# One language-model block: the squared relu's high part written by ScalarE instead of cast by VectorE

## The diff under test

ACT now squares the relu twice: first to bf16 into `g_hi`, then to fp32 into `act_g`. DVE's cast is gone. POOL's subtraction waits for the second square instead of the cast. PE still waits for `g_hi`'s semaphore, which now comes from ACT.

```diff
             def low_part(n, t, j):
-                pool.wait_ge(g_hi_ready, n * HC + t + 1)
+                pool.wait_ge(g_ready, n * HC + t + 1)
                 pool.tensor_tensor(g_lo[:, j % GR, :], act_g[:, j % GR, :], g_hi[:, j % GR, :], ALU.subtract).then_inc(g_lo_ready, 1)
...
             def square(n, t):
                 act.wait_ge(relu_ready, n * HC + t + 1)
+                act.activation(g_hi[:, t % GR, :], relu_z[:, t % ZR, :], ACT.Square).then_inc(g_hi_ready, 1)
                 act.activation(act_g[:, t % GR, :], relu_z[:, t % ZR, :], ACT.Square).then_inc(g_ready, 1)
...
-            def high_part(n, t):
-                dve.wait_ge(g_ready, n * HC + t + 1)
-                dve.tensor_scalar(g_hi[:, t % GR, :], act_g[:, t % GR, :], 1.0, None, ALU.mult).then_inc(g_hi_ready, 1)
-
...
-            for t in range(FRONT):
-                high_part(0, t)
...
-                    if more or t < TILES:
-                        high_part(n, t)
```

## What the kernel has to compute

```python
for s in SHRINKS:                     # 16 trial scales
    deq = clip(round(wb / (base * s)), -15, 15) * base * s
    err = sum((deq - wb) ** 2)        # keep the scale with the least error
...
h = maximum(turbo_linear(x, w_fc), 0.0)      # 512 -> 2048
return turbo_linear(h * h, w_proj)           # 2048 -> 512
```

## The kernel as it stood

| what | us |
|---|---|
| median of 3 executions | 1721.19 (1720.74 to 1721.32) |
| the profiled execution | 1720.52 |
| span of its profile | 1718.7 |
| PE busy | 1521.0 (88%) |
| DVE busy | 1278.3 (74%) |
| ACT busy | 1036.2 (60%) |
| POOL busy | 815.1 (47%) |

### Its profile

One profiled execution on the slowest core, in us unless ns is written; L12 is line 12 of the kernel. 1 busy time (PEld: TensorE's weight loads), 2 busy tenths in 40 slices (PEclk: granted clock), 3 DMA queues, 4 the chain that ended last, 5 costly groups with the idle time before them and its releaser, 6 DMA issues.

```text
span 1718.7 us, 20463 instructions
## 1 busy us (share of the span) xinstructions
PE 1521.0 (88%) x6524; PEld 719.8 (42%) x6524; DVE 1278.3 (74%) x1707; ACT 1036.2 (60%) x1361; POOL 815.1 (47%) x598
## 2 busy tenths in 40 slices
PE   4767768766799999999999999999999999999998
PEld 3334434333344444444444444444444444444443
DVE  4997979979888898888888898889898852322322
ACT  2856666666667585867667676768585833333332
POOL 4567676663344535353536454544545342222222
PEclk8888988888899999999999999999999999999999
DMA  3023222122135344443444344435343444343442
GB/s 111 2 91 116 92 104 77 61 83 86 61 114 181 152 159 159 159 159 145 150 177 159 134 159 159 160 135 189 147 159 147 159 157 157 146 174 151 159 176 99
DMA packets 59105, 230.58 MB, mean 134 GB/s; under 512 B 6192, under 2 KB 23088, under 8 KB 43184
## 3 DMA queue, kind: packets, MB, share of 16 engines
q1 hardware_dynamic: 40688, 212.12, 33.0%
q10 hardware_dynamic: 16320, 15.73, 2.9%
q0 software_dynamic: 2048, 2.10, 0.6%
HBM read 135.43 MB, written 94.50 MB: 134 GB/s over the span
## 4 chain that ended last, share of the span: by engine, by line
PE 61%; DVE 15%; POOL 10%; issue 7%; ACT 4%; DMA 1%; SPq 0%; DVEq 0%; POOLq 0%; ACTq 0%
PE bank L858 10%; PE bank L859 10%; PE bank L862 10%; PE bank L846 5%; PE bank L847 5%; PE bank L848 5%; DVE err L373 3%; PE bank L831 3%; PE bank L830 3%; PE bank L829 3%; POOL w_q L432 2%; DVE q_dif L368 2%; POOL w_clip L427 2%; POOL w_clip L422 2%; PE bank L770 2%
## 5 line engine op out<-in xcount | busy, mean ns | idle before, releaser
L648 POOL TENSOR_TENSOR g_lo<-mix,g_hi 128x512 bf16<-128x512 f32 x256 | 389.6, 1522 | 721.7 <-DVE g_hi L1280 721.7
L1053 ACT ACTIVATE mix<-bank,c_bias 128x512 f32<-128x512 f32 x256 | 175.5, 686 | 385.3 <-PE bank L848 385.3
L858 PE MATMUL bank<-pj_w,g_hi 128*128 128x512 bf16 x1024 | 396.9, 388 | 0.6
L859 PE MATMUL bank<-pj_w,g_hi 128*128 128x512 bf16 x1024 | 396.0, 387 | 0.0
L368 DVE SCALAR_TENSOR_TENSOR q_dif<-q_left,w_norm 128x1024 f32<-128x1024 uint8 x256 | 352.0, 1376 | 4.1
L309 ACT ACTIVATE q_left<-w_norm,q_max 128x1024 uint8<-128x1024 f32 x256 | 289.6, 1139 | 43.5 <-DVE w_norm L360 39.9
L373 DVE TENSOR_REDUCE err<-q_dif 128x16 f32<-128x1024 f32 x256 | 308.2, 1209 | 7.1 <-ACT q_dif L314 7.1
L1280 DVE TENSOR_SCALAR g_hi<-mix 128x512 bf16<-128x512 f32 x256 | 125.3, 489 | 246.5 <-ACT mix L1058 245.2
L314 ACT ACTIVATE q_dif<-q_dif,neg_top 128x1024 f32<-128x1024 f32 x256 | 291.2, 1137 | 8.9 <-DVE q_dif L368 8.9
L862 PE MATMUL bank<-pj_w,g_lo 128*128 128x512 bf16 x1024 | 295.1, 380 | 0.0
L1287 DVE SCALAR_TENSOR_TENSOR res<-bank,res 128x512 f32<-128x512 f32 x256 | 174.1, 741 | 57.0 <-PE bank L862 57.0
(11 more groups left out here) (160 smaller groups left out, 2026.3 us busy)
## 6 DMA issues: line engine op xcount, KB each, us to landing
acc_dram<-res SPq DMA_DIRECT2D x62, 1026.0 KB, 5.4
res<-acc_dram SPq DMA_DIRECT2D x62, 1026.0 KB, 5.3
x_sb<-x_dram SPq DMA_DIRECT2D x62, 768.0 KB, 6.3
out<-res SPq DMA_DIRECT2D x16, 1024.0 KB, 4.3
x_dram<-x_sb SPq DMA_DIRECT2D x16, 768.0 KB, 4.5
w_next<-w_fc ACTq DMA_DIRECT2D x15, 256.0 KB, 3.7
w_next<-w_proj ACTq DMA_DIRECT2D x15, 256.0 KB, 4.3
w_raw<-w_fc ACTq DMA_DIRECT2D x15, 256.0 KB, 2.8
```

Source lines behind the costliest of these rows:

```text
L648: pool.tensor_tensor(g_lo[:, j % GR, :], act_g[:, j % GR, :], g_hi[:, j % GR, :], ALU.subtract).then_inc(g_lo_ready, 1)
L858: pe.matmul(bank[O_BANK + k][:], ghi, w_h, start=(c == 0), stop=False)
L859: pe.matmul(bank[O_BANK + k][:], ghi, w_l, start=False, stop=False)
L1053: act.activation(relu_z[:, t % ZR, :], bank[Z_BANK[t % ZR]][:], ACT.Relu, bias=c_bias[:, par, t % HC:t % HC + 1]).then_inc(relu_ready, 1)
```

## Measured

The kernel now needs 3.3% less time.

The kernel takes 1664.14 us (1663.45 to 1665.18) against 1721.26 us for the one before: a ratio of 0.9668, 95% interval 0.9651 to 0.9684, or 57 us. The profiled execution has a span of 1662.2 us. The forecast was 1686 us with a range that began at 1668.

The account below looks back on a forecast made before the run. PE was taken to bound the MLP, waiting for the quantised unit; a gain of 2.5 to 3.3 us a body, 30 to 40 us over twelve, perhaps a few more from the clock, gave 1686 us, range 1668 to 1714.

Parts of the forecast that it names:

- What bounds the kernel: In the MLP: PE sets the time, nearly every slice full; its wait that counts is for the quantised unit.
- this wait in twelve bodies, 48 us: PE ahead of the transposes of w_q: about 4.05 us of standing a body, some 48 us in all.
- The gain of 2.5 to 3.3 us a body from the chain up to the quantised weights: Chain up to w_q in each quantising body: shortening it gains 2.5 to 3.3 us, 30 to 40 us over twelve.
- `w_scaled` starting four us earlier: On POOL: g_lo can run around 1057 us and w_scaled around 1058.3 instead of 1062.38; not all of it arrives.
- POOL no longer waiting 1.29 us for a cast behind DVE's additions: On POOL, at later g_lo tiles: they no longer wait for DVE either; no separate size given.
- Contention between POOL and DVE: On POOL: its work may stretch while DVE is busy, taking from the four us; no size given.
- Shorter stands may also keep PE's clock up, a few us more: On PE in the MLP: shorter waits may keep its clock up, worth a few us more.
- The second square does not hold PE up: On ACT: about 620 ns more a tile fits in 1.07 us of waiting for PE; PE should not feel it.
- The way to a slower kernel, a backlog on ACT: ACT's backlog does not drain, PE waits for g_hi or g_lo: 6 us a body less 3, 1757 us; slower 0.08.

## Afterwards

### Why the prediction was wrong

The main cause of the 57 us: with the cast off DVE the quantised weights came earlier. In eleven quantising bodies PE stood 4.05 us for them before and 1.24 us after, 31.0 us less in all, and because the stand is short now PE keeps its clock, which gives back another 23 us. With 3.3 us of POOL's work put in front of those weights the changed kernel took 1723.4 us (stand 4.52 us), as before the change: a long stand is enough to undo the gain.

**What bounds the kernel: right.** PE's work sets the time of the MLP, and it waited for one thing that counts. The last phase, which quantises nothing, gained nothing: from the last transposes to the end both kernels take 318.8 us. The forecast counted this wait in twelve bodies, 48 us; the last body has none, and it was 44.6 us.

**The gain of 2.5 to 3.3 us a body from the chain up to the quantised weights: right in size, 2.8 us measured, but mostly by another way.** The forecast credited it to `w_scaled` starting four us earlier. It did start 4.36 us earlier, and all but 0.41 us of it was lost at the next g_lo, which waits for ACT's square behind the next unit's norm. In the body that was followed, most of the 3.1 us by which w_q starts earlier came from POOL no longer waiting 1.29 us for a cast behind DVE's additions, which the forecast named without a price, and from long POOL instructions that got shorter, one from 2.82 to 1.90 us. Contention between POOL and DVE was named only as something that could take from the gain.

**"Shorter stands may also keep PE's clock up, a few us more": this term failed, and it put the time outside the range.** It was worth 23.2 us, three quarters of what the wait gave. The rows to size it were in the trace of before: 8 transposes and 12 matmuls behind the stand took 6.32 us at a granted clock of 0.55; at full clock they take 3.52. Putting the stand back in the changed kernel cost 36 us of waiting and 23 us of slow matmuls.

**How full DVE would be in a shorter body was left out of the forecast, and it is why a short stand alone is not enough.** With the cast kept and PE's transposes merely moved 12 matmuls later, the stand was 1.47 us and the clock full, yet the kernel took 1686.3 us and not 1664: DVE, busy 17.76 of 18 us in one stretch, started a cast 3.83 us behind its square, and PE stood another 1.47 us for g_lo in nine bodies. A cast of the same size that nobody reads, put back on DVE in the changed kernel, cost 33.5 us. Over most of the quantising bodies DVE was busy 87% of the time in the changed kernel, 90% with the transposes later and 94% with the extra cast. With the transposes later, the cast in place and DVE lightened by half of each error sum, the kernel took 1648.4 us, about 9 us of it gained ahead of the MLP's stands, and PE had no wait for g_lo. In the kernel before, PE had none either: its bodies were 2.4 to 3.6 us longer than with the transposes later, and that DVE caught up in this time is inferred, not shown by a run of its own.

**The second square does not hold PE up: right, as far as the waits show.** ACT has 123 us more work and PE never waits for it; ACT's own wait for PE ahead of the relu fell from 347 to 251 us. No run took the second square away by itself; it does stand ahead of the g_lo at which POOL lost its early start. The way to a slower kernel, a backlog on ACT, did not come about.

### What to carry to other kernels

Price a stand of TensorE by the time until its matmuls are back at their full pace, not by the wait alone: here 2.8 us of wait saved carried 2.1 us of clock with it. A long stand can also hide that another engine is nearly full: here a short stand with the cast kept opened new waits for g_lo. Before counting on its removal, look at the busy share of each engine in the shorter period that would result. When work moves from VectorE to ScalarE, look also at GpSimd's instructions that run beside it, which may become shorter, as the 2.82 us instruction did here.

The Trainium skill, "Perfetto Trace Analysis", section "Optimizing Scalar/DVE Operations", says that work may be moved to ScalarE when DVE is saturated, even where DVE would be the faster at it. The trace agrees: the square to bf16 takes ACT 625 ns where the cast had taken DVE 489, and the kernel gained.

### What the runs showed of the hardware

In the MLP, where PE is otherwise full, a stand of 4.05 or 4.5 us was followed by a stretch at the 1.2 GHz level, so that work which takes 3.52 us at 2.4 GHz took 4.9 to 6.5 us. After stands of 1.24, 1.47 and 1.7 us, in three kernels, the granted clock stayed at 1.00, the 2.4 GHz level.

The same GpSimd instruction can take much longer beside DVE's work: the `w_clip` multiplication (L422) took 1.90 or 2.82 us. In the kernel before it started at 1066.82 us, while DVE did this:

```profile
1066.66 1.21 DVE L368 SCALAR_TENSOR_TENSOR q_dif<-q_left,w_norm 128x1024 f32<-128x1024 uint8 x1
1067.80 2.71 DVE L1287 SCALAR_TENSOR_TENSOR res<-bank,res 128x512 f32<-128x512 f32 x4
```

DVE's first instruction ends at 1067.87; 1.90 us from there is 1069.77, close to POOL's end at 1069.64. After the change POOL came first, at 1031.04, and DVE paid:

```profile
1031.60 2.42 DVE L368 SCALAR_TENSOR_TENSOR q_dif<-q_left,w_norm 128x1024 f32<-128x1024 uint8 x1
```

It took 2.42 us instead of 1.21, ending 1.1 us behind POOL's. Over the kernel that instruction's mean rose from 1376 to 1503 ns, while g_lo's fell from 1522 to 1345. The Trainium skill, "SBUF — State Buffer", section "SBUF: two separate sides", gives a rule for it: DVE with two SBUF inputs and GpSimd share a pair of ports as an exclusive lock, and whichever starts first holds it for the whole instruction. The trace agrees in both directions, with 0.92 us lost by POOL in one case and 1.21 us by DVE in the other.
